# Front, round 0 and last round of a fused transformer kernel reordered, with eleven instead of ten products on zeros at the start and two times four instead of two times two around the first layer

**Profile.** One profiled execution on the slowest core, in us unless ns is written; L12 is line 12 of the kernel. 1 busy time (PEld: TensorE's weight loads), 2 busy tenths in 40 slices (PEclk: granted clock), 3 DMA queues, 4 the chain that ended last, 5 costly groups with the idle time before them and its releaser, 6 DMA issues.

```text
span 145.5 us, 3081 instructions; the slowest of 8 cores (139.2 to 145.5 us)
## 1 busy us (share of the span) xinstructions
PE 127.0 (87%) x1303; PEld 87.4 (60%) x1303; DVE 89.6 (62%) x154; ACT 54.0 (37%) x92; POOL 48.7 (33%) x42
## 2 busy tenths in 40 slices
PE   6994895399987987979999999999999879799991
PEld 2431742146447846757846887872898555587481
DVE  0452289697705759658989944988518388444231
ACT  4031716008657812481271394320059132313021
POOL 7252398300370609710005881004828501000000
PEclk9999999779999999999999999999999999999999
DMA  1978998820059980260000099930279999920202
GB/s 33 252 187 264 259 310 291 299 91 0 5 178 254 365 347 16 27 268 0 0 5 0 7 329 329 405 160 5 18 261 347 342 297 318 421 95 0 79 0 72
DMA packets 8141, 25.22 MB, mean 173 GB/s; under 512 B 2488, under 2 KB 2880, under 8 KB 6080
## 3 DMA queue, kind: packets, MB, share of 16 engines
q0 software_dynamic: 2304, 16.78, 33.1%
q1 hardware_dynamic: 4656, 8.15, 17.7%
q10 hardware_dynamic: 1168, 0.11, 0.6%
HBM read 23.98 MB, written 1.05 MB: 172 GB/s over the span
## 4 chain that ended last, share of the span: by engine, by line
PE 61%; DVE 9%; issue 9%; POOL 7%; DMA 6%; ACT 4%; ACTq 2%; POOLq 1%; DVEq 0%
PE ps L367 19%; PE ps L531 7%; PE ps L509 6%; PE ps L563 6%; DMA s_b2col<-in_b 6%; PE ps L452 3%; POOL s_late L1131 3%; PE ps L434 2%; DVE s_inside L852 2%; PE ps L462 2%; PE ps L353 2%; PE ps L415 2%; DVE s_wq_lo L870 2%; POOL s_wp_lo L1126 2%; PE ps L340 1%
## 5 line engine op out<-in xcount | busy, mean ns | idle before, releaser
L367 PE MATMUL ps<-s_wq_lo,s_ath 128*128 128x512 f32 x48 | 18.5, 407 | 4.3 <-DVE s_wq_lo L870 4.3
L367 PE MATMUL ps<-s_wq_hi,s_ath 128*128 128x512 f32 x48 | 18.8, 408 | 0.0
L367 PE MATMUL ps<-s_wq_hi,s_atl 128*128 128x512 f32 x48 | 18.1, 394 | 0.3 <-DVE s_atl L882 0.3
L1131 POOL DMA_INDIRECT s_lora<-in_w_lora,s_lora_rows x12 | 13.1, 1092 | 14.5 <-DVE s_lora_rows L860 11.9
L1106 POOL TENSOR_TENSOR s_pa<-s_pa,s_sma 128x320 f32<-128x320 f32 x4 | 2.9, 736 | 36.7 <-DVE s_sma L979 36.7
L367 PEld LDWEIGHTS ps<-s_wq_lo,s_ath 128*128 128x128 f32 x48 | 9.1, 194 | 7.1 <-DVE s_wq_lo L870 4.7
L531 PE MATMUL ps<-s_lora,s_work 128*32 128x512 f32 x96 | 10.9, 595 | 0.8 <-ACT s_work L729 0.8
L686 ACT ACTIVATE s_vbd<-ps 32x512 f32<-32x512 f32 x16 | 9.7, 604 | 2.8 <-PE ps L367 2.7
L367 PEld LDWEIGHTS ps<-s_wq_hi,s_atl 128*128 128x128 f32 x48 | 8.9, 188 | 2.6 <-DVE s_atl L882 0.7
L367 PEld LDWEIGHTS ps<-s_wq_hi,s_ath 128*128 128x128 f32 x48 | 8.9, 188 | 2.4 <-issue 0.8
L962 DVE TENSOR_REDUCE s_mx<-ps 128x16 f32<-128x512 f32 x8 | 5.5, 683 | 6.8 <-PE ps L452 6.8
(11 more groups left out here) (158 smaller groups left out, 278.8 us busy)
## 6 DMA issues: line engine op xcount, KB each, us to landing
s_wq_raw<-in_w_qkv SPq DMA_DIRECT2D x4, 512.0 KB, 9.4
s_x<-in_x SPq DMA_DIRECT2D x4, 256.0 KB, 11.8
s_wq_raw<-in_w_qkv SPq DMA_DIRECT2D x4, 256.0 KB, 13.0
s_wp_raw<-in_w_proj SPq DMA_DIRECT2D x1, 1024.0 KB, 14.0
s_wf_raw<-in_w_ffn SPq DMA_DIRECT2D x1, 1024.0 KB, 12.4
out_rows<-s_o_even SPq DMA_DIRECT2D x2, 256.0 KB, 4.8
s_ws<-in_w_scale SPq DMA_DIRECT2D x1, 256.0 KB, 9.9
s_bi<-in_bias SPq DMA_DIRECT2D x1, 256.0 KB, 10.7
```

The source lines that it names most:

```text
L367: return pe.matmul(ps[:, third, :], (ath, atl)[a][:, t, c, :], wq[b][:, c, third * CH:(third + 1) * CH], start=first, stop=last_one)
L1131: pool.indirect_dma_start(table(n), None, lora_src, bass.IndirectOffsetOnAxis(ap=lora_rows[:, n:n + 1].bitcast(U32), axis=0)).then_inc(arr ...
```

**Timings so far.**

| what | before |
|---|---|
| time, median of 3 | 148.14 us |
| profiled execution, its own time | 147.34 us |
| span of the slowest core | 145.5 us (cores 139.2 to 145.5) |
| TensorE busy (PE) | 127.0 us, 87% |
| VectorE (DVE) / ScalarE (ACT) / GpSimd (POOL) busy | 89.6 / 54.0 / 48.7 us |
| share of the chain that ended last: PE / DVE / POOL / DMA | 61 / 9 / 7 / 6% |
| DMA | 25.22 MB, mean 173 GB/s |

**Reference program.**

```
# cond: x [128,32,512] -> same shape
h   = gelu(einsum('bct,bch->bht', x * (channel < channel_count), W_sess[session]) + b_sess[session])
out = (einsum('bht,hs->bst', h, W2) + b2) * (position < seq_len)
# attn: 32 heads of 16
q, k, v = split(out @ w_attn.T); q, k = rope(q), rope(k)
y  = softmax(causal(q @ k.T / sqrt(16))) @ v
ak, av = split(adapter_wte @ w_attn.T)[1:]            # 10 prefix rows
y += gating * softmax(q @ ak.T / sqrt(512)) @ av
x  = x + y @ w_proj.T
# per-sequence matrix, then quantised feed-forward
z  = einsum('bsi,boi->bso', x, weight[adapter_ids])
z  = round(z / input_scale) * input_scale
x  = x + round((z @ (weight_ffn * weight_scale).T + bias) / output_scale)
```

**Patch.** Ahead of the loop VectorE's length tests (`inside_of`) and masks are placed differently around the low halves of the weights (`qk_low`), the session weights are chosen in two groups, the second bias comes as one row in one transfer and is turned into a column by a product and a sum, and TensorE makes all queries and keys of tile 0 before the hidden layer of tile 1. Of the first net on tiles 2 and 3 and of the first values, parts move behind the scores of round 0, with the prefix keys and prefix values turned in two steps. The last round is written out: the feed-forward of tile 2 is cut into column halves and passes that stand between the steps of tile 3, and its bias, rounding and last sum come after the quantisation of tile 3. Some PSUM banks are dealt out anew for this. The number of products on zeros changes in the first line.

```diff
-WARM, WARM_ON = 10, 2
+WARM, WARM_ON = 11, 4
...
-            for c in range(KC):
+            load_v(0)
+            load_x(2)
+            for c in range(1, KC):
                 load_v(c)
-            load_x(2)
             load_x(3)
...
-            def queries_keys(t):
-                last(pe, "k_kept", t)
-                done(pe, "at_high", t - 1)
-                for c in range(KC):
+            def queries_keys(t, cs=range(KC)):
+                if cs[0] == 0:
...
+                    done(pe, "at_high", t - 1)
+                for c in cs:
...
                             m = product(t, third, c, n, c == 0 and n == 0, c == KC - 1 and n == 2)
-                m.then_inc(S["qk_done"], 1)
+                if cs[-1] == KC - 1:
+                    m.then_inc(S["qk_done"], 1)
...
-                else:
-                    whole(pe, "x1_done", t)
-                for k in range(parts(t)):
+                for k in ks or range(parts(t)):
                     so_far(pe, "quant_done", t, k)
                     for c in chunks(t, k):
...
+                    for c in range(KC):
+                        m = pe.matmul(ps[:, Z[0], :], (qh, ql)[a][:, c, :], wf[b][:, c, :], start=(n == 0 and c == 0), stop=(n == 2 and c == KC - 1),
+                                      skip_group_check=True)
+                m.then_inc(S["z_done"], 1)
+
+            def feed_forward_part(k, ns):
+
+                t = TILES - 2
+                for n in ns:
+                    a, b = passes[n]
+                    done(pe, ("q_high", "q_low")[a], t)
+                    for c in range(KC):
+                        m = pe.matmul(ps[:, sums_in(t, 0), half_of(k)], (qh, ql)[a][:, c, :], wf[b][:, c, half_of(k)], start=(n == 0 and c == 0),
+                                      stop=(n == 2 and c == KC - 1), skip_group_check=True)
+                return m
+
+            def feed_forward_last():
+
+                t = TILES - 1
+                pe.wait_ge(S["bias_split"], 1)
+                for k in range(parts(t)):
+                    for n in range(2):
+                        pe.matmul(ps[:, Z[k], columns(t, k)], ones[:, :], bias_row[n][:, columns(t, k)], start=(n == 0), stop=False, skip_group_check=True)
                 for k in range(parts(t)):
...
-                pe.matmul(ps[:, B_V, :], warm[:, 0:P], warm[:, :], start=True, stop=True)
+                pe.matmul(ps[:, B_K, :], warm[:, 0:P], warm[:, :], start=True, stop=True)
             hidden_first(0)
             hidden_first(1)
+            done(pe, "selected", 1)
+            choose(1).then_inc(S["w_chosen"], 1)
             for n in range(WARM_ON):
-                pe.matmul(ps[:, B_V, :], warm[:, 0:P], warm[:, :], start=True, stop=True)
+                pe.matmul(ps[:, B_Y, :], warm[:, 0:P], warm[:, :], start=True, stop=True)
             condition_first(0)
             condition_first(1)
             turn_first(0)
             turn_first(1)
             queries_keys_first([(0, 0), (1, 0), (0, 2), (1, 2)])
-            done(pe, "selected", 1)
-            for t in range(1, TILES):
-                m = choose(t)
-            m.then_inc(S["w_chosen"], 1)
-            queries_keys_first([(2, 0), (2, 2), (3, 0), (3, 2)])
+            pe.wait_ge(S["a_out_first"], 2)
+            done(pe, "selected", 2)
+            choose(2)
+            choose(3).then_inc(S["w_chosen"], 1)
+            queries_keys_first([(2, 0), (2, 2), (3, 0), (3, 2), (0, 1), (1, 1), (2, 1), (3, 1)]).then_inc(S["qk_done"], 1)
             hidden(1)
-            queries_keys_first([(0, 1), (1, 1), (2, 1), (3, 1)]).then_inc(S["qk_done"], 1)
             prefix(1)
             condition(1)
+            turn(0)
             hidden(2)
             prefix(2)
-            turn(0)
-            turn_prefix()
             turn_a(1)
+            turn_prefix_keys()
             hidden(3)
-            condition(2)
-            values(0)
-            for t in range(TILES):
-                more = t + 1 < TILES
+            for t in range(TILES - 1):
                 scores(t)
                 prefix_scores(t)
                 if t:
                     turn_x(t - 1)
                 if t == 0:
+                    condition(2)
+                    values(0)
+                    queries_keys(1, range(2))
                     turn_a(2)
-                if more:
+                    queries_keys(1, range(2, KC))
+                    turn_prefix_values()
+                else:
                     queries_keys(t + 1)
-                if t == 0:
-                    condition(3)
                 if t:
                     adapt(t - 1)
                 attend(t)
+                if t == 0:
+                    condition(3)
                 turn_prefix_weights(t)
+                values(t + 1)
                 if t == 0:
                     turn_a(3)
-                if more:
-                    values(t + 1)
                 if t:
                     turn_q(t - 1)
-                if more:
-                    turn(t + 1)
+                turn(t + 1)
                 turn_values(t)
                 if t:
                     feed_forward(t - 1)
                 project(t)
-            turn_x(TILES - 1)
-            adapt(TILES - 1)
-            turn_q(TILES - 1)
-            feed_forward(TILES - 1)
+            u, t = TILES - 2, TILES - 1
+            scores(t)
+            turn_x(u)
+            prefix_scores(t)
+            adapt(u)
+            attend(t)
+            turn_q(u)
+            turn_prefix_weights(t)
+            feed_forward_part(0, (0, 1))
+            turn_values(t)
...
+            act.dma_start(b2row[:, :], b2.rearrange("(a o) -> a o", a=1).to_broadcast([P, TOK])).then_inc(b2_in, 16)
             for a in range(2):
                 act.dma_start(w2c[HID * a:HID * (a + 1), :], w2).then_inc(w2_in, 16)
-            for b in range(BPT):
-                act.dma_start(b2col[rows_of(b), :], b2.rearrange("(p a) -> p a", a=1)).then_inc(b2_in, 16)
             act.dma_start(ad[:, :, :], ad_t.rearrange("(c p) a -> p c a", p=P)).then_inc(ad_in, 16)
...
             keep_k(0)
             keep_q(0)
             spread_keys(0)
+            activate(2)
             at_high(1)
             activate(3)
-            act.wait_ge(S["ones_placed"], 1)
-            keep_v(0)
             act.activation(spare[:, 0:1], spare[:, 0:1], ACT.Exp)
...
                     act.activation(flat_c(wf[0][:, :, :]), flat_c(wf_scaled[:, :, :]), ACT.Copy).then_inc(S["wf_high"], 1)
                 if t == 0:
+                    act.wait_ge(S["ones_placed"], 1)
+                    keep_v(0)
                     keep_wp(1)
...
-                if t:
+                if t and more:
                     round_z(t - 1)
...
+            round_z(TILES - 2)
             round_last()
 
...
-            def place_sessions():
-                done(dve, "w_chosen", 1)
-                dve.tensor_copy(wsel[:, 1:TILES, :].rearrange("p t h -> p (t h)"), ps[:, B_W[1], HID:TILES * HID]).then_inc(S["w_placed"], 1)
+                select_of(BPT, 2 * BPT)
+                dve.wait_ge(b2_in, 16)
+                link(dve.tensor_tensor(b2row[:, :], b2row[:, :], const("same_c"), ALU.mult))
+                link(dve.tensor_reduce(b2col[:, :], b2row[:, :], AX.X, ALU.add))
+
+            def select_rest():
+                n = BATCH - 2 * BPT
+                dve.tensor_tensor(select[:, :, 2 * BPT * TOK:].rearrange("p k (b c) -> p k b c", c=TOK),
+                                  sel[:, :, 2 * BPT:].unsqueeze(3).broadcast_to([P, 2, n, TOK]),
+                                  const("same_c").unsqueeze(1).unsqueeze(1).broadcast_to([P, 2, n, TOK]), ALU.mult).then_inc(S["selected"], 1)
+
+            def place_sessions(n, a, b):
+                done(dve, "w_chosen", n)
+                dve.tensor_copy(wsel[:, a:b, :].rearrange("p t h -> p (t h)"), ps[:, B_W[a], HID * a:HID * b]).then_inc(S["w_placed"], 1)
 
...
             def masks():
+                dve.tensor_scalar(lora_rows[:, :], ints[:, AID], float(P), const("part"), ALU.mult, ALU.add).then_inc(S["rows_ready"], 1)
...
             def place_ones():
-                dve.tensor_scalar(lora_rows[:, :], ints[:, AID], float(P), const("part"), ALU.mult, ALU.add).then_inc(S["rows_ready"], 1)
...
                 dve.wait_ge(S["inside_ready"], 1)
-                if k == 0:
...
 
             setup()
             qk_high_first(0)
+            select_rest()
             a_out_first(0)
+            a_out_first(1)
             qk_high_first(1)
-            a_out_first(1)
             at_low_first(0)
-            place_sessions()
             at_low_first(1)
+            place_sessions(1, 1, 2)
             qk_low(1)
-            for t in range(1, TILES):
-                inside_of(t)
+            inside_of(1)
+            qk_low(3)
+            place_sessions(2, 2, TILES)
             masks()
-            qk_low(3)
             rope(0)
             a_out(1)
-            keep_prefix()
+            keep_prefix_keys()
```

(102 more changed lines are left out.)

74 lines of the change are left out of this document (43 added, 31 removed).

**Outcome.** The kernel now needs 1.5% more time.

The changed kernel is slower: the medians of 20 runs each are 148.75 us and, for the kernel before, 146.80 us. Over the runs in which neither die was held back at a lower clock the ratio is 1.0151, with a 95% interval of 1.0117 to 1.0185.

What follows compares the result with a forecast made beforehand. TensorE, busy for 87% of the span, was taken as the bound, so only its waits and low clock could yield time. 4.3 + 1.0 + 1.2 + 1.5 - 1.8 = 6.2 us took 148.14 to 141.9 us, range 139.2 to 145.0.

Steps and rivals of the forecast that it cites:

- The wait of 4.3 us for the low half of the weights goes: Front: one length test instead of three tests and two mask copies precedes VectorE's subtraction, ending TensorE's wait; 4.3 us gained.
- 1.0 us comes back from the clock in the front: Front, 28 to 42 us: granted clock 0.90 loses 1.4 us after the weights' wait; 1.0 us counted back.
- 1.2 us at the first layer: Front: of TensorE's 2.6 us wait for the first layer's output, 1.2 us goes through earlier bias and VectorE's reordered outputs.
- 1.8 us of new waiting for the rotation behind the masks: Front: two masks now stand between last product and rotation, with little for TensorE meanwhile; 1.8 us charged against the gain.
- Nothing for round 0, where the softmax has products to hide behind: Later in round 0: scores come before the first values, so products can hide the softmax; no gain or loss counted.
- 1.5 us in the last round: Last round: halved feed-forward products fill most of TensorE's 1.64 and 0.93 us idle; 1.5 us gained after extra costs.
- The rival that the prediction named for a slower kernel, at 149 us: TensorE runs dry behind masks, its clock falls, VectorE's longer round 0 list delays later steps; 149 us, chance of slower 0.03.

**Why the prediction was wrong.**

It forecast 141.9 us, a gain of 6.2 us; the kernel became 1.5% slower. **The main cause is round 0, and in it TensorE's clock.** The new order lengthens two stalls there, and the clock falls behind them far more often than before, nine times to 0.50 over the eight cores instead of once: time multiplied by one minus the granted clock, mean of the cores, went from 0.2 to 2.6 us in that round. The first stall is a wait of 2.6 us ahead of the turning of the prefix weights, where the kernel before waited 1.4 us. That transpose now shares a PSUM bank with the last condition, whose output VectorE reads only after the rotation of tile 1. The clock fell behind it on six of the eight cores. The second is a run of gaps of 0.9 to 1.6 us inside the scores on the cores of one die, made by GpSimd's gathers. The kernel before had 0.6 to 1.3 us of them on the same cores; there the clock fell behind them on one core of four, here on three. From the scores of round 0 to those of round 1 the changed kernel takes 28.4 to 35.4 us. With another bank for the condition and the gathers held until the scores are done it takes 25.0 us on all eight cores, and the time is 143.45 us, where on the same chip the changed kernel took 149.22 and the kernel before 148.39. The mean of the round over the cores is 31.4 and 30.6 us in two profiles of the changed kernel, 26.5 us with the bank alone, 29.1 us with the gathers alone and 25.0 us with both. What makes the clock fall behind such a stall on one core and hold on another stays open.

Step by step:

- *The wait of 4.3 us for the low half of the weights goes.* It went (0.2 us or nothing is left). But it was read from the slowest core and stood at 4.3 us on four of the eight; the others had 0.4 to 1.4 us there.
- *1.0 us comes back from the clock in the front, the part ahead of the loop.* Mis-sized, to nearly nothing: the low stretch came again behind other waits. By the measure above the clock takes 2.6 us ahead of the scores of round 0 in the kernel before, and 2.1 and 2.8 us in two profiles of the changed one. Over whole runs it takes more than before, because of round 0: 2.7 to 3.4 us in five runs of the kernel before (mean 3.1) and 3.9 to 6.0 us in thirteen of the changed kernel (mean 5.0), chosen as for the ratio. With ten products put into each of two waits (at the rotated keys and ahead of the prefix weights), cores 4 to 7 kept 1.00 and round 0 was 1.6 us shorter on the two that had lost only the half clock, with its wait as long as ever; so the clock is a cost of its own beside the waits. The Trainium skill, TensorE: Matmul & The Clock Gate, section "What's actually happening", says that the halved rate is the default and activity releases it; the rows agree: on core 1 of the changed kernel it is 0.50 from 36 to 38 us, behind the gaps at 32 to 35 us, and with the gathers held it is 1.00 over the whole step.
- *1.2 us at the first layer.* 0.6 us by the mean end of its turning (14.97 to 14.34 us). The bias no longer ends the wait, the first net's second weights do: 0.4 to 3.0 us on seven of the cores.
- *1.8 us of new waiting for the rotation behind the masks.* Mis-sized: 2.3 to 2.6 us of waiting on all cores, against 0.2 us before, and on six of them a low clock behind it.
- *Nothing for round 0, where the softmax has products to hide behind.* This is the step that failed: round 0 grew by 3.3 us more than the products moved into it (4.4 us on cores 0 to 3). TensorE indeed never waited for the softmax of round 0. The prediction looked at what may hide what, and not at the wait that the diff adds for a shared bank, nor at the gaps that the gathers make, nor at the clock behind either.
- *1.5 us in the last round.* 0.6 us with that round alone in the kernel before; its waits went from 2.4 to 1.9 us, since the products put in as filling wait 1.2 us for ScalarE. On two cores of that run the clock fell in the last round and it took 2.2 and 2.6 us longer than before.

Taken together the front gave 1.5 us instead of 4.7, the last round 0.3 us in the changed kernel, and round 0 took 3.3 us. The rival that the prediction named for a slower kernel, at 149 us, came near in kind: TensorE did run dry behind the masks and its clock fell. What it blamed in round 0, two length tests ahead of the softmax, did not matter: with both edits they are still there, and round 0 takes 25.0 us. VectorE's order mattered through the bank.

**What to carry to other kernels.**

When products are moved ahead, subtract the products that only changed sides before calling the earlier milestone a gain, and list each wait that the diff adds for a shared bank together with what stands ahead of its releaser in that engine's order. Then ask which transfers now fall on TensorE's small products, and price a wait with the low clock behind it: here taking away a wait of 2.6 us made the round 4.3 us shorter on a core whose clock had fallen behind it, while on a core whose clock held the same wait cost 2.6 us and no more (27.7 against 25.0 us). Look for the same stall in the kernel before, since only the growth is the change's. Read such waits on all cores, since the slowest one need not be typical.

**What the runs showed of the hardware.**

**Gathers and TensorE's instructions.** While three gathers of 1 MB each were under way on core 1 of the changed kernel (DMA share 0.73 and then 1.08 in the two stretches of 2 us with the gaps), TensorE's small products of round 0's scores stopped four times for 0.32 to 0.46 us with nothing to wait for that the profile shows. Such gaps stand on the cores of one die only (0 to 3 in five profiles, 4 to 7 in one of the changed kernel on another chip), and in the kernel before as well; with the gathers held back the 64 products ran through in 1.16 us. The Trainium skill, Runtime: NRT & Kernel Launch, section "Instruction fetch mechanics", says that the sequencer fetches its blocks by a DMA queue of its own, and that the cost is mostly hidden. The traces do not tie the gaps to that fetch: one packet of that queue lies near the scores where there are four gaps, and one lies there just as well with the gathers held and no gap (core 1, 29 to 32 us). Why the gaps come, and why on one die, stays open.

**A third level of the clock.** With ten products put into each of two waits, four of six runs had two or four cores of a die at a mean clock of 0.84 to 0.86, 12 to 28 us over the other cores; the profiled one shows 0.81 from 43 us to the end. A run of the kernel before has the same mark (164.33 us, cores 6 and 7 at 0.817 and 0.821 over their whole spans), and so has the profiled one of the changed kernel with another bank for the condition and the gathers held, on cores 6 and 7 from 114 us on. In the changed kernel it came for 5.9 us on cores 4 and 5 (from 43.5 us) and for 3.5 us on cores 6 and 7 (at 99 us), and ended again. The Trainium skill, TensorE: Matmul & The Clock Gate, section "Seeing it yourself", tells of a peak-current limiter at 13/16, which is 0.8125, that takes the whole die. The level agrees; here cores 2 and 3 had it while core 1 of the same die stayed at 1.000. Which of the two fillings brings it on was not tried.

**VectorE beside GpSimd.** One length test took 0.48 us alone and 2.62 us beside GpSimd's subtraction (core 1 at 30.62 us, then core 0; start us, us):

```profile
30.62 0.48 DVE L924 TENSOR_SCALAR s_inside<-s_inside,s_own_len 128x512 f32<-128x512 f32 x1
```

```profile
18.58 2.62 DVE L924 TENSOR_SCALAR s_inside<-s_inside,s_own_len 128x512 f32<-128x512 f32 x1
...
17.97 2.94 POOL L1196 TENSOR_TENSOR s_wq_lo<-s_wq_raw,s_wq_hi 128x1024 fp32r<-128x1024 f32 x1 [3.84 <-ACT s_wq_hi L719]
```

It ends 0.3 us behind the subtraction (21.20 against 20.91 us), which fits the Trainium skill, SBUF — State Buffer, section "SBUF: two separate sides": the port pair that the two engines share is an exclusive lock for a whole instruction.
